# A graph kernel whose first sum pass is cut to the rounds of its first class

## The edit

H5 runs over the 9 rounds of the other sum passes. Its term for the remaining positions is made in the last pass: `tab1` gets a third block of 64 columns with the row itself, the last pass gathers rows of 768 bytes, ScalarE scales the third block by a factor for each position (`near`), and VectorE adds it. Rows and first sums also go to one table `own`, which H5 gathers from and the last pass loads by one DMA where it had two. The edge pass stores four pieces for each group where it had three. The chunks of ScalarE are split 24, 24, 24, 28. In the last pass `target` comes after `deviation` on ScalarE, in both loops.

```diff
-    d.x1 = dram("x1", [NPOS + P, C], FP32)
-    d.tab = [dram(f"tab{t}", [NPOS + P, 2 * C], FP32) for t in range(2)]
+    d.tab = [dram("tab0", [NPOS + P, 2 * C], FP32), dram("tab1", [NPOS + P, 3 * C], FP32)]
+    d.own = dram("own", [NPOS + P, 2 * C], FP32)
...
-            sum_pass(nc, d, k, "H5", 5, gather=d.x1, chunks=(0, 52))
-            sum_pass(nc, d, k, "H4", 4, gather=d.tab[0], store=d.tab[1][:, C:2 * C], chunks=(52, 68))
-            sum_pass(nc, d, k, "H3", 3, gather=d.tab[1], store=d.tab[0][:, C:2 * C], chunks=(68, 84))
-            sum_pass(nc, d, k, "H2", 2, gather=d.tab[0], store=d.tab[1][:, C:2 * C], chunks=(84, NCH))
+            sum_pass(nc, d, k, "H5", 5, gather=d.own, chunks=(0, 24))
+            sum_pass(nc, d, k, "H4", 4, gather=d.tab[0], store=d.tab[1][:, C:2 * C], chunks=(24, 48))
+            sum_pass(nc, d, k, "H3", 3, gather=d.tab[1], store=d.tab[0][:, C:2 * C], chunks=(48, 72))
+            sum_pass(nc, d, k, "H2", 2, gather=d.tab[0], store=d.tab[1][:, C:2 * C], chunks=(72, NCH))
... (edge pass)
-                act.activation(far_sum[:, s, :, 0:C], back[s % 2][:, :, 0:C], ACT.Copy).then_inc(far_back[s], 1)
-                act.wait_ge(far_back[s], i + 1)
-                for t in d.tab:
-                    act.dma_start(records(t, i, s), far_sum[:, s]).then_inc(sum_away[s], 16)
+                act.wait_ge(row_away[s], i * 64)
+                act.activation(far_sum[:, s], back[s % 2][:, :, 0:C], ACT.Copy).then_inc(far_back[s], 1)
...
-                act.dma_start(records(d.x1, i, s), row[:, s]).then_inc(row_away[s], 16)
+                act.dma_start(records(d.tab[1], i, s), given[:, s]).then_inc(row_away[s], 16)
+                act.dma_start(records(d.tab[0], i, s), given[:, s, :, 0:2 * C]).then_inc(row_away[s], 16)
+                act.dma_start(records(d.own[:, 0:C], i, s), far_sum[:, s]).then_inc(row_away[s], 16)
+                act.dma_start(records(d.own[:, C:2 * C], i, s), row[:, s]).then_inc(row_away[s], 16)
... (sum pass)
-            column = 2 if first else 0
-            return eng.value_load(k.rounds[0:1, column:column + 1], min_val=2, max_val=ROUNDS)
+            return eng.value_load(k.rounds[0:1, 0:1], min_val=2, max_val=ROUNDS)
... (last pass)
-                sp.dma_start(own[:, s], position_rows(d.tab[0][:, 0:C], i, s)).then_inc(own_in[s], 16)
-                sp.dma_start(row[:, s], position_rows(d.x1, i, s)).then_inc(own_in[s], 16)
+                sp.dma_start(both_own[:, s], position_rows(d.own, i, s)).then_inc(own_in[s], 16)
...
+            def near_part(i, s):
+                act.wait_ge(gathered[s], i * (HT * 16) + HT * 16)
+                act.wait_ge(z_ready[s], i)
+                for j in range(HT):
+                    last = act.activation(near[:, s, j], rows[:, s, j, 2 * C:3 * C], ACT.Copy,
+                                          scale=Dk[:, ds(i * (NS * HT) + (s * HT + j), 1)])
+                last.then_inc(near_ready[s], 1)
...
-            staggered(act, more, NS, (0, target), (0, deviation), (1, result))
+            staggered(act, more, NS, (1, near_part), (3, deviation), (4, target), (4, result))
             with act.Fori(n, end) as i:
                 for s in range(NS):
-                    target(i, s)
                     deviation(i, s)
                 for s in range(NS):
+                    target(i, s)
                     result(i, s)
...
-                dve.tensor_tensor(z[:, s], value[:, s], bc(k.nd[:, position_tiles(i, s), 3], C), ALU.mult
-                                  ).then_inc(z_ready[s], 1)
+                dve.tensor_tensor(weighed[:, s], value[:, s], bc(k.nd[:, position_tiles(i, s), 3], C), ALU.mult
+                                  ).then_inc(weighed_ready[s], 1)
+
+            def add_near(i, s):
+                dve.wait_ge(near_ready[s], i + 1)
+                dve.wait_ge(weighed_ready[s], i + 1)
+                dve.tensor_tensor(z[:, s], weighed[:, s], near[:, s], ALU.add).then_inc(z_ready[s], 1)
...
-            staggered(dve, more, NS, (0, fetch), (1, mix), (3, add_ahead), (1, weigh), (3, whole_with_ahead), (2, running_sum),
-                      (3, moments), (3, spread), (4, shifts))
+            staggered(dve, more, NS, (0, fetch), (1, mix), (3, add_ahead), (1, weigh), (3, whole_with_ahead), (1, add_near),
+                      (3, moments), (2, running_sum), (3, spread), (4, shifts))
```

More of the change, by code:

```diff
@@ L68 @@
 ROUNDS = 49
-TAIL_W = (NPOS + P - ROUNDS * 1024) * 2 * C // P
+TAIL_W = (NPOS + P - ROUNDS * 1024) * 3 * C // P
 SPLIT = (0, 112, NP)
@@ L402, in _ @@
                 act.dma_start(d.x_ext[N:N + 1, :], zeros[0:1, 0:EXT]).then_inc(fills, 16)
-                act.dma_start(d.x1[ROUNDS * 1024:, :].rearrange("(p r) f -> p (r f)", p=P),
-                              zeros[:, 0:TAIL_W // 2]).then_inc(fills, 16)
-                for t in d.tab:
-                    act.dma_start(t[ROUNDS * 1024:, :].rearrange("(p r) f -> p (r f)", p=P), zeros[:]).then_inc(fills, 16)
+                for t, width in ((d.tab[0], 2), (d.tab[1], 3), (d.own, 2)):
+                    act.dma_start(t[ROUNDS * 1024:, :].rearrange("(p r) f -> p (r f)", p=P),
+                                  zeros[:, 0:TAIL_W // 3 * width]).then_inc(fills, 16)
                 with act.Fori(0, EB // 2) as i:
@@ L1013, in edge_pass @@
         u = sb("u", [P, NS, GT, C])
-        row = sb("row", [P, NS, GT, C])
-        far_sum = sb("far_sum", [P, NS, GT, 2 * C])
+        given = sb("given", [P, NS, GT, 3 * C])
+        row, far_sum = given[:, :, :, 2 * C:3 * C], given[:, :, :, 0:C]
         zero = sb("zero", [P, BANK], BF16)
@@ L1024, in edge_pass @@
             "back_done", "u_done", "small", "M2_done", "std_done", "shift_done")
-        idle_ready, chunk_summed, far_back, row_ready, row_summed, sum_away, row_away = slots(
-            "idle_ready", "chunk_summed", "far_back", "row_ready", "row_summed", "sum_away", "row_away")
+        idle_ready, chunk_summed, far_back, row_ready, row_summed, row_away = slots(
+            "idle_ready", "chunk_summed", "far_back", "row_ready", "row_summed", "row_away")
         zeroed, begun = sem("zeroed_M"), sem("begun_M")
@@ L1139, in sum_rows @@
                 pe.wait_ge(row_ready[s], i + 1)
-                pe.matmul(k.sums_ps[0:GT, 0:GT * C], ends[:, s], row[:, s].rearrange("p j c -> p (j c)"),
+                pe.matmul(k.sums_ps[0:GT, 0:GT * C], ends[:, s], row[:, s],
                           start=False, stop=True, skip_group_check=True).then_inc(row_summed[s], 1)
@@ L1179, in give_sums @@
                 act.wait_ge(u_done[s], i + 1)
-                act.wait_ge(sum_away[s], i * 32)
-                act.activation(far_sum[:, s, :, 0:C], back[s % 2][:, :, 0:C], ACT.Copy).then_inc(far_back[s], 1)
-                act.wait_ge(far_back[s], i + 1)
-                for t in d.tab:
-                    act.dma_start(records(t, i, s), far_sum[:, s]).then_inc(sum_away[s], 16)
+                act.wait_ge(row_away[s], i * 64)
+                act.activation(far_sum[:, s], back[s % 2][:, :, 0:C], ACT.Copy).then_inc(far_back[s], 1)
             def deviation(i, s):
@@ L1194, in make_rows @@
                 act.wait_ge(row_summed[s], i)
-                act.wait_ge(row_away[s], i * 16)
                 for j in range(GT):
@@ L1207, in _ @@
                 groups = NI if s < 2 else NI - 1
-                act.wait_ge(sum_away[s], groups * 32)
-                act.wait_ge(row_away[s], groups * 16)
+                act.wait_ge(row_away[s], groups * 64)
         @block.vector
@@ L1215, in _ @@
             dve.memset(st[:], 0.0)
-            dve.memset(far_sum[:, :, :, C:2 * C], 0.0)
+            dve.memset(given[:, :, :, C:2 * C], 0.0)
             dve.memset(pairT[0:C], 0.0)
@@ L1466, in sum_pass @@
     first = coef == 5
-    width = C if first else 2 * C
+    width = gather.shape[1]
     with ExitStack() as scope:
@@ L1497, in rounds @@
         def rounds(eng):
-            column = 2 if first else 0
-            return eng.value_load(k.rounds[0:1, column:column + 1], min_val=2, max_val=ROUNDS)
+            return eng.value_load(k.rounds[0:1, 0:1], min_val=2, max_val=ROUNDS)
         def rounds_more(eng):
-            column = 3 if first else 1
-            return eng.value_load(k.rounds[0:1, column:column + 1], min_val=1, max_val=ROUNDS - 1)
+            return eng.value_load(k.rounds[0:1, 1:2], min_val=1, max_val=ROUNDS - 1)
         @block.gpsimd
@@ L1564, in weigh @@
                     dve.wait_ge(gathered[s], i * (HT * 16) + HT * 16)
-                    of, weight = rows, k.nd[:, position_tiles(i, s), 0]
+                    of, weight = rows[:, s, :, C:2 * C], k.nd[:, position_tiles(i, s), 0]
                 else:
                     dve.wait_ge(value_ready[s], i + 1)
-                    of, weight = value, k.nd[:, position_tiles(i, s), 3]
-                dve.tensor_tensor(z[:, s], of[:, s], bc(weight, C), ALU.mult).then_inc(z_ready[s], 1)
```

(25 more changed lines are left out.)

## The program it belongs to

```python
# second layer; norm[e] = deg_inv_sqrt[row[e]] * deg_inv_sqrt[col[e]]
result = coeffs[0] * x
tx = x
for k in range(1, POLY_DEGREE + 1):
    tx = segment_sum(norm[:, None] * tx[col], row, num_segments=N)
    result = result + coeffs[k] * tx
...
x = _layernorm(x + first_layer(x, ...))
x = _layernorm(x + second_layer(x, ...))
```

## Baseline

| what | before |
|---|---|
| profiled execution, time | 4631.71 us |
| profiled execution, span | 4630.0 us |
| busy PE / DVE / ACT / POOL | 47% / 61% / 43% / 55% |
| gathers of H5: first to last start | 2969.1 to 3314.5 us, 200 of them |
| gathers of H4, H3, H2: first to last start | 3332.1 to 3683.1 us, 216 of them |
| DMA bytes | 439.41 MB, 95 GB/s mean |

### Its profile

One profiled execution on the slowest core, in us unless ns is written; L12 is line 12 of the kernel. 1 busy time (PEld: TensorE's weight loads), 2 busy tenths in 40 slices (PEclk: granted clock), 3 DMA queues, 4 the chain that ended last, 5 costly groups with the idle time before them and its releaser, 6 DMA issues. The chain is left out here.

```text
span 4630.0 us, 70841 instructions
## 1 busy us (share of the span) xinstructions
PE 2185.9 (47%) x10111; PEld 1339.9 (29%) x10111; DVE 2822.5 (61%) x12909; ACT 2012.1 (43%) x4945; POOL 2541.6 (55%) x2627
## 2 busy tenths in 40 slices
PE   6885554777777465655555655322233311111000
PEld 4664442444444233333333333111111100000000
DVE  7777788888778465666555655533344455555543
ACT  6886664666656233434333333244434311111332
POOL 5654443555555555555555555355455566666555
PEclk9997877999999666777767767555555555555555
DMA  3202332555555333333333333366544422222221
GB/s 107 69 19 73 85 82 54 159 160 164 159 162 162 94 91 82 86 89 85 90 83 84 87 88 84 66 148 149 145 127 129 118 53 51 51 50 52 58 58 43
DMA packets 775244, 439.41 MB, mean 95 GB/s; under 512 B 546657, under 2 KB 654120, under 8 KB 775085
## 3 DMA queue, kind: packets, MB, share of 16 engines
q1 hardware_dynamic: 505364, 237.54, 19.9%
q10 hardware_dynamic: 186902, 117.03, 8.8%
q0 software_dynamic: 82944, 84.52, 8.7%
HBM read 261.53 MB, written 179.97 MB: 95 GB/s over the span
## 5 line engine op out<-in xcount | busy, mean ns | idle before, releaser
L1078 POOL DMA_INDIRECT nd_M<-nd,at_M x400 | 392.5, 981 | 504.1 <-issue 483.9
L937 POOL DMA_INDIRECT rec<-rec_sb,pos x392 | 389.2, 993 | 325.8 <-issue 315.0
L1715 POOL DMA_INDIRECT out_x<-res_L,to_L x392 | 387.6, 989 | 275.9 <-issue 140.5
L1535 ACT ACTIVATE node_H<-node_H,mean,M2n 125x64 f32<-125x64 f32 x800 | 291.0, 429 | 440.6 <-issue 400.8
L1083 POOL DMA_INDIRECT pair_M<-x_ext,at_M x400 | 378.3, 946 | 121.9 <-issue 121.9
L1105 PE MATMUL back_M<-ident,sums_M 128*128 128x128 f32 x784 | 267.7, 440 | 337.3 <-issue 337.3
L855 PE MATMUL gps<-table,hiT 125*128 125x400 bf16 x1568 | 337.5, 364 | 176.1 <-DVE picked L789 131.7
L1105 PEld LDWEIGHTS back_M<-ident,sums_M 128*128 128x128 f32 x784 | 189.8, 297 | 436.5 <-issue 436.5
L1514 POOL DMA_INDIRECT rows_H<-x,at_H x200 | 188.7, 944 | 203.3 <-issue 156.9
L537 POOL DMA_INDIRECT rows_y<-in_x,at_y x196 | 187.6, 957 | 202.3 <-ACT edge_x L564 140.5
L1514 POOL DMA_INDIRECT rows_H<-tab,at_H x216 | 204.3, 946 | 164.3 <-issue 123.0
(11 more groups left out here) (301 smaller groups left out, 7274.9 us busy)
## 6 DMA issues: line engine op xcount, KB each, us to landing
tab<-far_sum_M ACTq DMA_DIRECT2D x196, 256.0 KB
hibc_f<-dst_hi_rows SPq DMA_DIRECT2D x98, 256.0 KB
hibc<-hi_rows SPq DMA_DIRECT2D x98, 256.0 KB
srcbc<-src_rows SPq DMA_DIRECT2D x98, 256.0 KB
x_ext<-wide SPq DMA_DIRECT2D x100, 231.0 KB
wide<-in_x SPq DMA_DIRECT2D x100, 224.0 KB
chunk_M<-in_x SPq DMA_DIRECT2D x100, 224.0 KB
node_H<-in_x ACTq DMA_DIRECT2D x100, 224.0 KB
```

Source lines behind the costliest of these rows:

```text
L937: pool.indirect_dma_start(out=d.rec, out_offset=bass.IndirectOffsetOnAxis(ap=pos[:, s, j:j + 1], axis=0), in_=rec[:, s, j, :], in_offset=N ...
L1078: pool.indirect_dma_start(out=nd[:, s, j, :], out_offset=None, in_=d.nd, in_offset=bass.IndirectOffsetOnAxis(ap=at[:, s, j, 0:1], axis=0), ...
L1535: last = act.activation(node[:, s, j], node[:, s, j], ACT.Identity, scale=k.M2n[:, col], bias=k.mean2[:, col])
L1715: pool.indirect_dma_start(out=d.out, out_offset=bass.IndirectOffsetOnAxis(ap=to[:, s, j:j + 1], axis=0), in_=res[:, s, j, :], in_offset=No ...
```

## Timing with the edit

Change in run time: +0.46%.

The changed kernel takes 4649.8 us against 4630.06 us of the kernel before, medians of 24 runs each: a ratio of 1.0046, 95% interval 1.0035 to 1.0058. It is slower by about half a per cent. The profiled execution spans 4639.3 us.

The account below looks back on a forecast made before the run. The prediction took ScalarE's 100 chunks, not GpSimd's gathers, as the bound of the sum passes. Its terms, -40 + 25 - 55 + 5, made about 65 us less than the 4630.06 us before: 4555 us, range 4485 to 4625.

Parts of the forecast that it names:

- the edge pass: Edge pass: four stores in place of three, on an engine under 40% busy, were forecast to lose 5 us.
- the end loop: End loop of the last pass: deviations ahead of targets save 0.3 us on each of 192 scatters, about 55 us gained.
- the sum passes: Four sum passes: bound by ScalarE's 100 chunks, 6.5 us each plus 30 us for starts; 720 becomes 680, 40 us gained.
- the main loop of the last pass: Last pass's main loop: gather-to-scatter round trip 0.5 us longer, half of that for each of 100 groups, 25 us lost.

## Looking back

### Why the prediction was wrong

It forecast 4555 us, some 65 us less; the time rose by 20 us. Against the forecast the edge pass cost 77 us more and the end loop 59 us more, while the sum passes came out 28 us and the main loop of the last pass 37 us better.

**The step that failed: the edge pass.** The prediction gave the fourth store "on an engine under 40% busy" 5 us. The edge pass became 82 us longer, and this is the main cause of the outcome: the stores' number at that place, not their bytes. ScalarE issues the stores itself, between the result rows of one group and the source row of the next, and stood there for 3.04 us in each group in place of 0.76. VectorE, which needs that source, waited for it 4.07 us in each group in place of 1.57. The busy share shows none of this, since issuing is not counted as busy; it stood in the timeline of the kernel before, as 0.94 us for two issues, and the prediction did not use it. Adding two stores of a single row each to the kernel before, with its three stores gathered at the same place, raised the edge pass from 1426.1 to 1488.6 us and made the whole 1.43% (0.98 to 1.88) slower than the kernel before; two stores of 128 KB raised it to 1493.4 us, and a difference of 5 us between two traces is no more than that of two unaltered edge passes (1420.3 and 1427.3 us). Taking one store out of the change, with every byte kept, brought the edge pass down from 1502.4 to 1433.4 us and made the kernel 0.94% (0.64 to 1.24) faster than the kernel before. That run also turned pieces of 256 bytes into pieces of 512, but the stores of one row show that more stores alone cost nearly as much.

**The rival that looked best in the two traces fell.** It was the place of the stores. Moving the three old stores to the new place left the time unchanged (ratio 0.9999, 0.9978 to 1.0019), though it put 1.2 us more into each group's gap: long waits that the old order had, 212.4 us of them on ScalarE with no engine named as their releaser, went down to 24.7 us. Up to a gap of about 2 us the pass has that slack; from there to 3 us it pays 0.6 to 0.7 us for each of 98 groups. Moving the four stores of the change to ScalarE's idle time took ScalarE's gap away and brought VectorE's wait for the source down to 0.89 us, and yet made the edge pass longer, 1539.7 us, with 382.2 us of those long waits. Why they come and go is open, and so it is not shown that the pass would be short if ScalarE only did not stand there.

TensorE's clock fell with the passes, and its share is not separated. The mean granted clock between 1600 and 2850 us, as a share of full speed and averaged over its two levels, was 0.69 before, 0.66 with the three stores gathered, 0.61 with two stores of one row added there, 0.60 after the change and 0.63 with one store less. It is not where the loss began, since the two small stores alone brought it from 0.66 to 0.61. Nor does it order the passes by itself: with the four stores moved to ScalarE's idle time it was 0.67, and that pass was the longest. But a slower TensorE may carry a part of the 82 us.

**The sum passes: right in mechanism, too small in size.** The prediction took ScalarE's 100 chunks, not GpSimd's gathers, as the bound, and forecast 40 us gained of 720. They gained 68 us (729.6 to 661.4), 6.6 us for a chunk with the starts included. The prediction had 6.5 us for a chunk and 30 us more for the starts, and this 30 was the term that was too large; its 720 us for the passes before was 10 too small. That GpSimd had nothing to do shows in its waits between 3052 and 3710 us of the changed kernel, for the addresses at the starts of the passes, and in its last gather of the sum passes:

```profile
POOL rows_H L1511 <- DVE at_H L1550: 179.7, 15, 49.6
```

```profile
L1511 POOL DMA_INDIRECT rows_H<-tab,at_H x216: 942/947/1068, 3209.9 to 3636.4; - x108
```

In the kernel before the same wait was 87.7 us. The last gather of the sum passes starts 77 us ahead of the first of the last pass (3636.4 and 3713.8 us), where it was 14 us (3683.1 and 3696.7). In 50 us of that time ScalarE is the only compute engine at work, and runs 81 activations of its chunks:

```profile
3650.00:3700.00 50.00, 0.00 (x0) 0.00 (x0) 0.00 (x0) 27.61 (x81) 0.00 (x0) 0.50 0.35 103
```

No run altered the chunks, so this bound is read from the traces and not tested. Of 128 gathers saved, some 220 us at the old pace, a third reached the time.

**The main loop of the last pass: wrong in sign.** Forecast were 25 us lost, because the round trip from a gather to a scatter would grow by 0.5 us. It grew by 0.19 us (7.45 to 7.64 us in one group each), and the loop became 12 us shorter. On the two other chips the loop of the changed kernel was shorter too, by 3 to 8 us. The new addition stands between operations of VectorE that were there anyway. What made the loop shorter is not settled; GpSimd's waits for ScalarE's results went from 49.5 to 26.1 us between 3720 and 4270 us.

**The end loop: a second step that failed.** Forecast were 55 us gained, because ScalarE's targets would no longer hold up the deviations; the loop became 4 us longer. ScalarE's waits for the scatters did go, 155.5 us in the kernel before between 4300 and 4610 us, 19.2 us after. But new waits came in their place, in the changed kernel between 4305 and 4615 us:

```profile
DVE st_L L1833 <- remote: 83.6, 23, 4.9
POOL out_x L1718 <- ACT res_L L1755: 78.5, 12, 7.5
```

VectorE waits for its own operation's signal, and GpSimd as long as before (78.4 us). With this order alone in the kernel before, the end loop took 359.6 us against 345.6 us, and the whole was slower by 0.39% (0.18 to 0.59). So the order is itself a loss; what delays the signals is open.

### What to carry to other kernels

Count the DMA issues of a compute engine as its work: the median issue of a store took 0.26 to 0.89 us here, not in the order of the bytes, and in the edge pass the engine's next operation came after it. Before a table is split or added, look for an order of columns that lets neighbours leave in one store; here that turned a loss of 0.46% into a gain of 0.94%. Removing a wait is not the same as gaining its time: here the targets' wait for the scatters went from 155.5 to 19.2 us, and waits elsewhere took its place.

### What the runs showed of the hardware

The bytes of a store did not decide how long its issue held ScalarE. Medians of 98 issues each were 0.26 and 0.37 us for one row of 256 bytes, 0.43 to 0.89 us for 128 KB in pieces of 256 bytes, and 0.38 us for 384 KB. The Trainium skill (Perfetto Trace Analysis, section "DMA Instruction — HWDGE (DVE, Sync)") says that such a record ends when the sequencer is free for its next instruction, and leaves out the movement of the data; the trace agrees, since in the edge pass ScalarE's next operation follows the last issue by 0.12 or 0.13 us in most of the groups shown, and by about 0.5 us in some others.

While GpSimd issued indirect DMAs back to back, VectorE could wait for microseconds for the signal of an operation whose record had ended: 4.85 us in the changed kernel's end loop, during which GpSimd started four scatters, 1.28 us apart. SyncE, which waits for the same signal, issued its next load only after that; the first view below joins two of its loads in one line, the second shows when the later one was issued.

```profile
4404.82 0.46 DVE L1818 SCALAR_TENSOR_TENSOR y_L<-own_L,Dc_L 128x64 f32<-128x64 f32 x2
4405.20 6.29 SPq L1691 DMA_DIRECT2D own_L<-own  x2
4406.02 0.97 POOL L1718 DMA_INDIRECT out_x<-res_L,to_L  x1 [0.30 <-issue]
...
4409.86 0.97 POOL L1718 DMA_INDIRECT out_x<-res_L,to_L  x1 [0.30 <-issue]
4410.14 0.35 DVE L1833 BATCH_NORM_STATS2 st_L<-y_L 128x6 f32<-128x64 f32 x2 [4.85 <-remote]
```

```profile
4410.79 0.70 SPq L1691 DMA_DIRECT2D own_L<-own  x1
```

In the kernel before, whose ScalarE gave GpSimd a pause of about 3.2 us in each round, the end loop shows no such wait. No run took GpSimd's DMAs away, so this is a coincidence in time, not a shown cause.
